# Splits of the attention output two chunks ahead, light layers as a pipeline over chunks, one batch's ranking moved into the heavy branch

### What does this kernel compute?

```python
x = x + _L0_xattn_ref(_layernorm(x), ctx_1024, mask, Wq, Wkv, Wo)   # x: (4, 1024, 512)
x = x + _L0_ffn_ref(_layernorm(x), ...)

def _L0_ffn_ref(x, ...):
    light_out = feedforward(x, gamma_l, w1_l, b1_l, w2_l, b2_l)       # 512 -> 256 -> 512, every token
    s = jnp.einsum('bnd,d->bn', x, routing_token)
    scores = coor_descent(s, 50, effective_k, 1.0)                    # 50 dependent rounds
    selected_scores, selected_indices = jax.lax.top_k(scores, 512)    # 512 of 1024 tokens of a batch
    routed = jnp.take_along_axis(x, selected_indices[..., None], axis=1)
    routed_out = feedforward(routed, gamma_h, w1_h, b1_h, w2_h, b2_h) # 512 -> 2048 -> 512
    ...
    return light_out + heavy_out                                      # heavy added to its tokens
```

### Which lines change?

In `project_out` the split of chunk c + 2 is placed in the work on chunk c, and o is loaded up to four chunks ahead. In `light_and_route` a chunk's result is formed one chunk later than its hidden layer: TensorE works in the order hidden(c), transposes of c + 1, results of c - 1, interleaved; results have four banks, transposes two (four before), the input z and the split of the hidden values two buffers each. VectorE's routing steps get fixed places: ten rounds a chunk in chunks 0 to 4, the ranking of batch 0 in chunks 5 and 6. The ranking of batch 1 moves into `heavy`, now beside the first 12 stages with those of batches 2 and 3, and the transposes of the next batch there move one stage later. The gather of batch 0's chosen tokens waits for the transposes of chunk 6, whose buffer it takes. The heavy part's gamma and first bias are loaded in the light part, and one slice of its first weights, whose memory the ranking's row shares, waits for the ranking.

```diff
             load_x(1)
+            load_o(2)
+            load_o(3)
             sp.dma_start(w1_raw[:, :, :], rows_by_tile(w1, KT)).then_inc(w_loaded[1], 16)
             sp.dma_start(w2_raw[:, :, :], rows_by_tile(w2, ML)).then_inc(w_loaded[2], 16)
             for c in range(LCHUNKS):
                 if c + 2 < LCHUNKS:
-                    load_o(c + 2)
                     load_x(c + 2)
+                if c + 4 < LCHUNKS:
+                    load_o(c + 4)
...
-                if 1 <= c < LCHUNKS - 1:
-                    split_hi(c + 1)
+                if c + 2 < LCHUNKS:
+                    split_hi(c + 2)
...
-                if 1 <= c < LCHUNKS - 1:
-                    split_lo(c + 1)
+                if c + 2 < LCHUNKS:
+                    split_lo(c + 2)
...
-            load_row(0)
+            pool.dma_start(row[:, :], score_row[0:N].rearrange("(a n) -> a n", a=1).partition_broadcast(P)
+                           ).then_inc(row_in, 16)
             pool.wait_ge(weight_done, 1)
             pool.wait_ge(ids_ready, 1)
             pool.wait_ge(placed, 1)
-            load_row(1)
...
+            pool.wait_ge(turned, (LCHUNKS - 1) * KT)
             pool.wait_ge(slot_loaded, 16)
             for t in range(ST):
...
             def load_w1(n):
+                if n == KT:
+
+                    sp.wait_ge(placed, 1)
...
+                if c >= 3:
+                    load_w2(c - 3)
+                if c >= 2:
+                    store_out(c - 2)
+            load_w1(KT)
+            for c in range(LCHUNKS - 2, LCHUNKS):
+                load_w2(c - 1)
+                store_out(c)
+            load_w2(LCHUNKS - 1)
             sp.wait_ge(w1_arrived, 16 * 2 * KT)
...
-                for t in range(TILE):
-                    beside_slot(i + ML + KT + t)
+                hidden(c, 0)
+                turned_hi(c + 1, 0)
+                turned_hi(c + 1, 1)
+                if c < BASES:
+                    act.wait_ge(levelled, rounds_of(c)[-1] + 1)
+                    act.activation(lg[:, :], level[:, :], ACT.Ln, scale=float(2 ** LIFT)).then_inc(logged, 1)
+                turned_hi(c + 1, 2)
+                turned_hi(c + 1, 3)
+                if c + 1 < BASES:
+                    exponent(c + 1)
+                if c + 1 == BASES:
+                    act.wait_ge(chosen_cut, 1)
+                    act.activation(chosen[:, :], above[:, :], ACT.Exp).then_inc(chosen_done, 1)
+                    act.wait_ge(chosen_done, 1)
+                    act.dma_start(score_row.rearrange("(n p) -> n p", p=P), chosen[:, :]).then_inc(row_out, 16)
+                hidden(c, 1)
             act.wait_ge(row_out, 16)
 
...
+            def before_turned(c):
+
+                if c < BASES:
+                    rounds = len(rounds_of(c))
+                    step(2)
+                    hidden_lo(c - 1, 1)
+                    add_y(c - 2, 2)
+                    step(2)
+                    add_y(c - 2, 3)
+                    step(3)
+                    hidden_lo(c, 0)
+                    step(rounds - 7)
+                else:
+                    ranks_here = 2 if c == BASES + 1 else 0
+                    if c == BASES:
+                        step()
+                    hidden_lo(c - 1, 1)
+                    add_y(c - 2, 2)
+                    step(ranks_here)
+                    add_y(c - 2, 3)
+                    step(ranks_here)
+                    if c < LCHUNKS:
+                        hidden_lo(c, 0)
+
+            def after_turned(c):
+                if c < LCHUNKS:
+                    turned_lo(c + 1, 0)
+                    turned_lo(c + 1, 1)
+                add_y(c - 1, 0)
+                if c < BASES:
+                    step()
+                if c < LCHUNKS:
+                    turned_lo(c + 1, 2)
+                add_y(c - 1, 1)
+                if c < LCHUNKS:
+                    turned_lo(c + 1, 3)
+                if c == BASES:
+                    step(3)
+                if c == BASES + 1:
+                    step(2)
+
+            step()
...
+            for c in range(LCHUNKS + 1):
+                before_turned(c)
+                after_turned(c)
+            for t in (2, 3):
+                add_y(LCHUNKS - 1, t)
...
+                if n == 0:
+                    pe.wait_ge(z_loaded[c % 2], 16 * (c // 2 + 1))
+                if c * KT + n >= 2:
+
+                    pe.wait_ge(z_is_lo, c * KT + n - 1)
+                for t in range(TILE):
+                    last = pe.transpose(ps[:, TB + n % 2, t * P:(t + 1) * P], z[:, c % 2, t, n * P:(n + 1) * P],
+                                        ident[:, :])
...
             for c in range(LCHUNKS):
-                hidden(c)
-                if c + 1 < LCHUNKS:
-                    turn(c + 1)
-                result(c)
+                hidden(c, 0)
+                hidden(c, 1)
+                turn(c + 1, 0)
+                turn(c + 1, 1)
+                result(c - 1, 0)
+                turn(c + 1, 2)
+                result(c - 1, 1)
+                turn(c + 1, 3)
+                result(c - 1, 2)
+                result(c - 1, 3)
+            for t in range(TILE):
+                result(LCHUNKS - 1, t)
...
+            load_rest(0)
+            for b in range(1, B):
+                pool.wait_ge(placed, b)
+                scatter_tokens(pool, ranks, slots, b, scattered[b])
+                if b == 1:
+                    load_z(1)
...
-                    b, t = tile // NT_B + 2, tile % NT_B
-                    done = rank_tile(dve, ranks, junk, rows[:, b - 2, :], b, t, counted, done)
+                    b, t = tile // NT_B + 1, tile % NT_B
+                    if t == 0:
+                        dve.wait_ge(rows_loaded[(b - 1) % 2], 16 * ((b - 1) // 2 + 1))
+                    done = rank_tile(dve, ranks, junk, rows[:, (b - 1) % 2, :], b, t, counted, done)
                     if t == NT_B - 1:
-                        place_tokens(dve, ranks, b, counted, done, added, placed)
...
-            dve.wait_ge(small_loaded, 48)
-            dve.wait_ge(rows_loaded, 16)
...
-                if b == 0 and m < NT_B:
+                if b == 0 and m < (B - 1) * NT_B // 2:
                     rank_others(m)
```

More of the change, by code:

```diff
@@ L990 @@
 LIFT = 40
-SLOTS_PER_CHUNK = ML + KT + TILE
 def rounds_of(base):
     return range(base * PER_BASE, min((base + 1) * PER_BASE, ROUNDS))
[L999 to L1016, removed]
 def rank_tile(dve, ranks, junk, row, b, t, counted, done):
@@ L1038, in rank_tile, with place_tokens @@
     return done + 2
-def place_tokens(dve, ranks, b, counted, done, added, placed):
+def place_tokens(dve, ranks, b, counted, done, added, first, placed):
     counts, rank1, rank, place = (ranks[n] for n in ("counts", "rank1", "rank", "place"))
@@ L1063, in by_token, with light_and_route @@
     return bass.IndirectOffsetOnAxis(slot[:, s, 0:1].bitcast(I32), 0)
-def light_and_route(nc, z_rows, x1, out, scores, score_row, slots, light_w, gamma, b1, b2, w1_split, w2_split,
-                    weights, ranks, slot, z_heavy, w2_arrived, consts):
+def light_and_route(nc, z_rows, x1, out, scores, score_row, slots, light_w, gamma, b1, b2, gamma_h, b1_h,
+                    w1_split, w2_split, weights, ranks, row, junk, slot, z, heavy_cols, w2_arrived, consts):
     ident = consts["ident"]
@@ L1091, in light_and_route @@
         ps = ctx.enter_context(nc.psum_tensor("d_ps", [P, 8, CH], F32))
-        TB, TBS, MB, YB = 0, 4, 4, 6
-        small_loaded, b2_loaded = sem("small_loaded"), sem("b2_loaded")
+        TB, MB, YB = 0, 2, 4
+        small_loaded, b2_loaded, heavy_loaded = sem("small_loaded"), sem("b2_loaded"), sem("heavy_loaded")
         pick_made, bias_made = sem("pick_made"), sem("bias_made")
         same_made, before_made, ids_ready = (sem(n) for n in ("same_made", "before_made", "ids_ready"))
-        z_loaded, turned, mid_done, y_done = (sem(n) for n in ("z_loaded", "turned", "mid_done", "y_done"))
+        z_loaded = [sem(f"z_loaded{u}") for u in range(2)]
+        turned, mid_done, y_done = (sem(n) for n in ("turned", "mid_done", "y_done"))
         z_is_hi, z_is_lo, g_done, g_is_hi, g_is_lo = (
@@ L1106, in light_and_route @@
             sem(n) for n in ("chosen_cut", "chosen_done", "sel_done", "minus_done", "weight_done"))
-        row_out, row_in = sem("row_out"), [sem(f"row_in{b}") for b in range(2)]
+        row_out, row_in = sem("row_out"), sem("row_in")
         counted, added, placed = (sem(n) for n in ("counted", "added", "placed"))
@@ L1326, in routing @@
                 done = 1
[L1327 to L1331, removed]
-                    place_tokens(dve, ranks, b, counted, done, added, placed)
-                    yield
[L1335 to L1339, removed]
@@ L1341, in _, with step @@
-            next(route_steps)
+                dve.wait_ge(row_in, 16)
+                for t in range(NT_B):
+                    done = rank_tile(dve, ranks, junk, row, 0, t, counted, done)
```

(142 more changed lines are left out.)

101 lines of the change are left out of this document (40 added, 61 removed).

### What did one profiled run look like?

One profiled execution on the slowest core, in us unless ns is written; L12 is line 12 of the kernel. 1 busy time (PEld: TensorE's weight loads), 2 busy tenths in 40 slices (PEclk: granted clock), 3 DMA queues, 4 the chain that ended last, 5 costly groups with the idle time before them and its releaser, 6 DMA issues. The chain is left out here.

```text
span 2817.3 us, 50194 instructions
## 1 busy us (share of the span) xinstructions
PE 2523.3 (90%) x15584; PEld 2225.8 (79%) x15584; DVE 2024.0 (72%) x3859; ACT 1769.0 (63%) x3173; POOL 547.4 (19%) x676
## 2 busy tenths in 40 slices
PE   2799999999999999999999999999946575799998
PEld 2689889988988998898899889889935454588886
DVE  5589779978978997897899789689934476442232
ACT  3478768867876886787788588678834441111110
POOL 0013203221320232132023113212200001121110
PEclk7899999999999999999999999999968787899999
DMA  8421222132121213212131222303155254401100
GB/s 316 159 74 47 50 76 95 39 105 75 51 64 59 95 40 103 77 49 87 38 96 43 96 83 48 112 9 102 38 186 175 99 194 158 146 16 45 45 31 15
DMA packets 143363, 242.06 MB, mean 86 GB/s; under 512 B 33122, under 2 KB 69506, under 8 KB 138372
## 3 DMA queue, kind: packets, MB, share of 16 engines
q1 hardware_dynamic: 128980, 202.05, 22.4%
q0 software_dynamic: 9280, 22.07, 2.8%
q10 hardware_dynamic: 4848, 14.70, 1.3%
HBM read 177.77 MB, written 61.00 MB: 85 GB/s over the span
## 5 line engine op out<-in xcount | busy, mean ns | idle before, releaser
L633 DVE TENSOR_TENSOR b_ptlo<-b_ps,b_pthi 128x512 fp32r<-128x512 f32 x1024 | 661.0, 686 | 74.4 <-ACT b_pthi L566 66.7
L566 ACT ACTIVATE b_pthi<-b_ps 128x512 fp32r<-128x512 f32 x1024 | 596.3, 598 | 144.6 <-PE b_ps L730 116.9
L730 PE MATMUL b_ps<-ident,b_probs 128*128 128x128 f32 x4096 | 592.9, 273 | 9.3 <-DVE b_ptlo L633 7.2
L745 PE MATMUL b_ps<-b_pthi,b_vs 128*128 128x256 f32 x2048 | 586.4, 312 | 5.4 <-DVE b_ptlo L633 5.4
L555 ACT ACTIVATE b_probs<-b_probs,b_lowest 128x1024 f32<-128x1024 f32 x512 | 584.9, 1143 | 9.7 <-DVE b_lowest L620 9.7
L745 PE MATMUL b_ps<-b_ptlo,b_vs 128*128 128x256 f32 x2048 | 520.8, 280 | 0.0
L730 PEld LDWEIGHTS b_ps<-ident,b_probs 128*128 128x128 f32 x4096 | 473.8, 140 | 49.7 <-DVE b_ptlo L633 15.4
L745 PEld LDWEIGHTS b_ps<-b_pthi,b_vs 128*128 128x128 f32 x2048 | 386.1, 189 | 14.8 <-DVE b_ptlo L633 8.7
L745 PEld LDWEIGHTS b_ps<-b_ptlo,b_vs 128*128 128x128 f32 x2048 | 388.2, 190 | 5.2
L620 DVE CUSTOM_DVE_ANT_0 b_probs<-b_ps,b_mask_add,b_lowest 128x1024 f32<-128x1024 f32 x256 | 327.6, 1280 | 38.0 <-DVE b_lowest L620 35.7
L710 PE MATMUL b_ps<-b_ks,b_qhi 128*128 128x512 f32 x1024 | 330.0, 403 | 8.6 <-DVE b_lowest L620 8.6
(11 more groups left out here) (179 smaller groups left out, 3633.0 us busy)
## 6 DMA issues: line engine op xcount, KB each, us to landing
raw<-ctxT SPq DMA_DIRECT2D x18, 1024.0 KB, 5.8
b_mask_in<-mask SPq DMA_DIRECT2D x64, 256.0 KB, 3.7
b_raw<-ctxT SPq DMA_DIRECT2D x16, 1024.0 KB, 6.6
w_hi_heads<-w_split SPq DMA_DIRECT2D x8, 1536.0 KB, 8.4
w_lo_heads<-w_split SPq DMA_DIRECT2D x8, 1536.0 KB, 12.1
a_xin<-x SPq DMA_DIRECT2D x8, 1024.0 KB, 7.0
xnT<-a_xt ACTq DMA_DIRECT2D x8, 1024.0 KB, 4.2
b_raw<-xnT SPq DMA_DIRECT2D x8, 1024.0 KB, 6.5
```

The source lines that it names most:

```text
L566: act.activation(pthi[:, g % RING, :], ps[:, TB + g % TBANKS, :], ACT.Copy).then_inc(pt_hi, 1)
L633: dve.tensor_tensor(ptlo[:, g % RING, :], ps[:, TB + g % TBANKS, :], f32(pthi[:, g % RING, :]), ALU.subtract).then_inc(pt_lo, 1)
L730: last = pe.transpose(ps[:, TB + g % TBANKS, m * NB + nt * P:m * NB + (nt + 1) * P], probs[:, j % 2 * NT + nt, col:col + P], ident[:, :])
L745: last = pe.matmul(ps[:, OB, 0:NB], vs[:, 2 * d + m, j % HALF, :], pt[:, v % RING, m * NB:(m + 1) * NB], start=(d == 0 and m == 0 and pt i ...
```

### What were the times without the change?

| | |
|---|---|
| time, median of 3 runs | 2809.75 us (2806.3 to 2815.65) |
| profiled execution, its own time / its span | 2818.93 us / 2817.3 us |
| granted clock of TensorE over the span | 0.949 |
| busy: TensorE, VectorE, ScalarE | 2523.3, 2024.0, 1769.0 us |
| third chunk of project_out starts / first transposes of the light part | 2108.51 us / 2237.31 us |
| first hidden layer of the light part starts / last result added | 2242.64 us / 2422.47 us |
| first hidden layer of the heavy part starts / span ends | 2440.72 us / 2817.3 us |

### What was predicted before the run?

Outside 2100 to 2440 us TensorE was taken to bind; in the light part VectorE binds the first five chunks. Gains of 48 (project_out), 34 (light part) and about 4 (gap) sum to 86, taken as 80: 2730 us, range 2708 to 2762.

### What happened to the run time?

The edit saved 3.1% of the run time.

The changed kernel takes 2722.97 us (median of 4 runs, 2721.75 to 2728.06) against 2812.7 us for the kernel before on the same chip: ratio 0.9686, 95% interval 0.9662 to 0.9711, or 3.1% less time.

A forecast was written before the change was run, and what follows sets the result against it.

The forecast's parts named there:

- The largest term: In project_out, low splits two chunks ahead: 11.5 us a chunk in place of about 19.5, six times 8, 48 us.
- the light part in sum: Light part, first hidden layer to last addition: 138 us in place of 180, 42 less, of which 34 counted.
- the gap before the heavy part: The 18 us before the heavy part shorten by about 4, with constants loaded early.
- The first five chunks: In the light part, VectorE binds these chunks: 5 times 16.5 us.
- Chunk 6: In the light part, this chunk was to take 17 us.
- the last chunk with the drain: At the end of the light part: 14 us for chunk 7 and 10 to drain.
- The heavy part: Ranking runs there under a full TensorE, so four more such stages cost little.
- The way to the other side: Light part held at 180 us, project_out at 19.5 a chunk, late ranking baring waits: about 2835 us; slower 0.02.
- Its third part: Late ranking leaves about 25 us of scatter, gather and second-batch waits bare.

### Why was the prediction right?

The forecast was 2730 us (2708 to 2762), from 86 us of gains of which 80 were taken; the kernel took 2722.97 us. It held. The largest term held with its mechanism, the light part in sum, and the gap before the heavy part went the other way.

**The main cause: TensorE no longer waits for splits in `project_out`.** I had counted 48 us: six chunks at 11.5 us in place of 19.5. A chunk came to 10.9 us. Of the 8.6 us a chunk, 6.0 were the wait for VectorE's low split and 2.6 the slower products after it (2.07 us for the first four in place of 1.07, and the next two groups of four slow as well). TensorE's clock has two levels, 1.2 and 2.4 GHz; amid that stretch the granted clock of a 20 us window went from 0.83 of the full rate to 1.00. VectorE and ScalarE, busy 16.4 and 15.8 of 20 us, keep up, and so do the loads at 274 GB/s. With this part alone the kernel took 2766.0 us against 2822.1, a ratio of 0.981, and the stretch 113.7 us in place of 165.8; it is the larger half of the whole gain, whose ratio is 0.9686.

**The light part: right in sum, by errors that cancel in part.** My sum of chunks was 138 us, 42 less than before, and I counted only 34 for waits I couldn't place; it took 140.8 us, 39 less. The first five chunks took 83.9 us (forecast 82.5). I had said that VectorE, busy some 16 us a chunk, binds them; it was busy 65.1 of the 83.9 us, 13.0 a chunk, and TensorE 70.9, in the first three at a granted clock of 0.75 to 0.91. TensorE's waits there, 14.6 us, were all for low splits of VectorE, so the two hold each other up, and that 16.5 a chunk came out is in part luck. Chunk 6 was mis-sized: 23.4 us for 17, since four tiles are ranked there ahead of the splits of the transposes, and TensorE waits 7.19 us for those; the last chunk with the drain took 19.5 for 24.

The 39 us divide by runs: with batch 1's ranking moved and nothing else the light part took 164.1 us (16 us); with the splits ahead and VectorE's routing steps in other places as well, and each result still in its own chunk, 155.2 (9 us); the changed kernel, which has places of its own, gives TensorE the results of the chunk before and has four banks, took 140.8 (14 us). I had named the result bank as the largest wait, and it was, 15.5 us of it while VectorE waited for the row to rank. That wait went by places, without the lag: the chunk that holds it fell from 33.0 to 20.0 us in the run with the other places. Four banks are not needed in the new order, since with two of them the changed kernel's light part took 143.6 us; four in the old order were not tried. In the last 14 us TensorE has other work where it waited and additions stand behind fewer rounds; what each is worth, and how far other places could do without the lag, stays open.

**The term that failed: the gap before the heavy part.** I had it shorten by 4 us, since constants come early and "scatter and gather of batch 0 now end close to the drain". It grew by 3.4, from 18.3 to 21.7 us. The constants did help: TensorE's wait for the low split behind the heavy part's first transposes fell from 7.7 to 0.7 us. But the ranking came no sooner. The places of batch 0's chosen tokens are known 121.9 us after the light part's first hidden layer in both kernels (at 2364.5 us before, at 2303.1 after); what got shorter lies behind them. Before, 58.0 us of the light part were left to hide the chain of scatter, list and gather, which was over 27.8 us after the places. In the changed kernel 18.9 us are left, up to the last addition at 2322.1, and the heavy part's transposes start at 2337.6, 34.4 us after the places. With four tiles of batch 0's ranking moved behind the splits of the transposes the 7.19 us wait of TensorE went and the light part ended 2.8 us sooner, but the gap grew to 28.0 us: TensorE does not bind there. With three 1 MB loads moved behind the gather it was 29.3 us from the places to the transposes, and the gap 16.5. A second queue ran almost as late: SyncE, with the output's last stores and the last weights, was through 1.0 us before GpSimd's chain, so both have to be shortened. On the price of the small transfers, the Trainium skill ("DMA: Bandwidth & Descriptors", Anatomy of one DMA) puts about 2 us of fixed time on a DMA issued by GpSimd. The trace agrees for the 4 KB list of slots, with 2.5 us to landing; with the loads later the list took 3.9, and the gathers took 3.6 us before and 6.6 beside the big loads, so here the fixed time is a floor, not a forecast.

**The heavy part: as forecast.** 376.4 us for 376.6, though VectorE ranks 24 tiles there in place of 16; TensorE stays busy 20.00 of 20 us beside the ranking. TensorE is not busy throughout the rest of the span either (129 of the first 200 us, before and after), but the change leaves that alone.

**The way to the other side did not come.** It needed VectorE's order to hold the light part at 180 us and loads to hold `project_out`; neither did. Its third part, the bare chain of scatter and gather, did come, with some 15 us bare in place of 25 (34.4 less 18.9).

### What carries over to other kernels?

When the engine that binds a stage waits a fixed time at each chunk for an operand that another engine makes beside its own chunk's work, make that operand one chunk sooner; count the half-rate products behind each wait with the wait. Where two engines hand a chunk to and fro, first move work that no one needs yet out of the stage, then give the waiting engine the last stage of the chunk before (14 us here, together with new places for the routing steps and more banks, of which two banks were worth 2.8 us). And when a stage gets faster, ask which of its results come sooner, and add up the chains that ran hidden under it: here the ranking ended no sooner, a chain of 34 us behind it came out at the stage's end, and a queue of stores and loads ended 1 us before that chain.

### What was not expected of the hardware?

The attention part, with the same code in all kernels, took between 2064.2 and 2083.5 us up to the first product of `project_out` in the nine profiled executions, 19 us apart, while the granted clock of TensorE from 200 to 1800 us was 0.99 in each of them (in the first 200 us it was 0.82 to 0.91, and 0.91 in the slowest); medians of the kernel before were 2805.7 to 2822.1 us in four sets of runs. What sets it was not tried. Differences of a few us between these kernels are read from stretches behind that part, not from totals.

Small scatters waited longer beside big loads: the wait after the last of eight was 3.29 us with the three loads out of the way and 8.82 with them. It was 6.06 us in the kernel before, and 11.24 with the ranking of chunk 6 put behind the splits; what makes these two differ was not taken apart.
